# Expert outputs added to the residual in DRAM by the scatter, and three reorderings in two attentions

### Which function is being tuned?

```python
x = x + _L0_xattn_ref(_layernorm(x), ctx, ctx, ...)  # 16 heads of 16; l2-normalised queries and keys; out + Qp, layernorm
x = x + _L0_ffn_ref(_layernorm(x), ...)              # mixture of 8 experts, top 2, beside a dense path
x = x + _L1_xattn_ref(_layernorm(x), ctx, ...)       # 16 heads of 64, 375 keys
x = x + _L1_ffn_ref(_layernorm(x), ...)
# the mixture:
vals, idx = jax.lax.top_k(gp, 2); vals = vals / jnp.sum(vals)
h = relu(einsum('td,edf->tef', t, W1) + b1); eo = einsum('tef,efd->ted', h, W2) + b2
moe = einsum('te,ted->td', cw, eo)                   # cw: the two gates of a token
dense = relu(x @ D1 + d1b) @ D2 + d2b
return rp[..., 0:1] * moe + rp[..., 1:2] * dense
```

### Which lines change?

Experts: the row that travels with a token now carries its gate beside its number. VectorE scales a block's output by that column, and the scatter adds it to the token's row in DRAM, where the residual has been stored before. The padding rows of a block go to 128 separate rows (an iota in `zeros`), not to one. Behind the loop the residual is fetched once and only measured. First attention's heads: the normalising of batch b + 3 stands ahead of the residual of batch b - 1, and the loop is written out. Second attention: the transposed probabilities have 8 buffers, the value products come two heads later, at even heads behind the scores, and the projection with them.

```diff
-        g.zeros = sbuf(g, stack, "zeros", [P, D + 1])
+        g.zeros = sbuf(g, stack, "zeros", [P, D + 2])
...
+            nc.gpsimd.iota(g.zeros[:, D:D + 1].bitcast(mybir.dt.uint32), pattern=[[0, 1]], base=0, channel_multiplier=1,
...
 def attention0_heads
-            for b in range(2):
-                body(b, b, True, True)
-            with eng.Fori(1, HALF // 2 - 1) as turn:
...
+            for b in range(HALF):
+                body(b, b % 2, b + 1 < HALF, b + 2 < HALF)
...
+                    norm(2)
...
-                    if ahead2:
-                        norm(b + 2)
                     if past(b):
                         copy_out(b - 1)
...
                         o_lo(b - 1)
+                    if b + 3 < HALF:
+                        norm(b + 3)
+                    if past(b):
                         residual(b - 1)
...
 def experts
+                sp.wait_ge(s["added"], BATCH)
+                sp.dma_start(m.tokens, xs[:, :, :]).then_inc(s["kept"], 16)
...
-                    for k in range(TOP):
-                        tokens = m.outs[1 + k * TOK:1 + (k + 1) * TOK, :].rearrange("(q b) d -> q b d", b=BATCH)
-                        sp.dma_start(gathered[:, k, some, :], tokens[:, some, :]).then_inc(s["fetched"][c], 16)
+                    sp.dma_start(xs[:, some, :], m.tokens[:, some, :]).then_inc(s["fetched"][c], 16)
...
+                pool.wait_ge(s["kept"], 16)
...
-                    nc.gpsimd.indirect_dma_start(m.outs, bass.IndirectOffsetOnAxis(dest[u][:, :], 0), out_t[u][:, :],
-                                                 None).then_inc(s["stored"][u], 16)
+                    nc.gpsimd.indirect_dma_start(m.outs, bass.IndirectOffsetOnAxis(dest[u][:, 0:1].bitcast(mybir.dt.uint32), 0),
+                                                 out_t[u][:, :], None, compute_op=ALU.add).then_inc(s["stored"][u], 16)
...
-                                           ALU.mult, ALU.add).then_inc(s["b_out"], 1)
+                                           ALU.mult, ALU.add).then_inc(s["b_full"], 1)
+                    dve.wait_ge(s["b_full"], j + 1)
+                    dve.wait_ge(s["b_dest"], 2 * j + 3 - int(is_last(j)))
+                    v.tensor_scalar(out_t[u][:, :], out_t[u][:, :], dest[u][:, 1:2], None, ALU.mult).then_inc(s["b_out"], 1)
...
-                    for k in range(TOP):
-                        wait(dve, s["combined"], TOP * b + k)
-                        v.scalar_tensor_tensor(xs[:, b, :], gathered[:, k, b, :], m.gate[k][:, b:b + 1], xs[:, b, :],
-                                               ALU.mult, ALU.add).then_inc(s["combined"], 1)
...
+                    v.bn_stats(g.stats[:, b, :], xs[:, b, :]).then_inc(s["measured"], 1)
...
 def attention1
-        P_BUFS, T_BUFS = 8, 4
+        P_BUFS = T_BUFS = 8
...
-        Y_AT, EXPS_AHEAD = 4, 3
+        Y_AT, EXPS_AHEAD = 6, 3
...
+                        if h % 2 == 0 and h >= 4:
+                            values(b, u, (h - 4) // 2)
+                        elif h % 2 == 0 and not (isinstance(b, int) and b == 0):
+                            values(b - 1, 1 - u, HPAIRS - 2 + h // 2)
...
-                        if h % 2 and h > 1:
-                            values(b, u, (h - 3) // 2)
-                        elif h == 1 and not (isinstance(b, int) and b == 0):
-                            values(b - 1, 1 - u, HPAIRS - 1)
...
-                    wait(act, s["pv"], b * HPAIRS + h // 2 - 1)
+                    wait(act, s["pv"], b * HPAIRS + h // 2 - 3)
...
-                        if h == 9:
+                        if h == 11:
                             o_hi(b, 0)
-                        if h == 1 and not (isinstance(b, int) and b == 0):
+                        if h == 3 and not (isinstance(b, int) and b == 0):
                             o_hi(b - 1, 1)
```

More of the change, by code:

```diff
@@ L180, in _ @@
             pool.wait_ge(s_ident, 3)
+            nc.gpsimd.iota(g.zeros[:, D:D + 1].bitcast(mybir.dt.uint32), pattern=[[0, 1]], base=0, channel_multiplier=1,
+                           allow_small_or_imprecise_dtypes=True).then_inc(s_ident, 1)
+            pool.wait_ge(s_ident, 4)
 def splitter(g, name, s_w, splits):
@@ L1024, in mixture_buffers @@
     m.table = sbuf(g, where, "m_table", [NQ, BLOCKS], mybir.dt.int32)
-    m.rows = nc.dram_tensor("m_rows", (BLOCKS * P, D + 1), F32).ap()
-    m.outs = nc.dram_tensor("m_outs", (1 + TOP * TOK, D), F32).ap()
-    m.xn = sbuf(g, where, "m_xn", [P, BATCH, D + 1])
+    m.rows = nc.dram_tensor("m_rows", (BLOCKS * P, D + 2), F32).ap()
+    m.outs = nc.dram_tensor("m_outs", (P + TOK, D), F32).ap()
+    m.tokens = m.outs[P:P + TOK, :].rearrange("(q b) d -> q b d", b=BATCH)
+    m.xn = sbuf(g, where, "m_xn", [P, BATCH, D + 2])
     m.out_t = [sbuf(g, where, f"m_out{u}", [P, D]) for u in range(2)]
@@ L1045, in mixture_buffers @@
     zero.sem, zero.loads = g.sem("m_zeroed"), [
-        (m.rows.rearrange("(r p) d -> p r d", p=P), g.zeros[:, :].unsqueeze(1).broadcast_to([P, BLOCKS, D + 1]))]
+        (m.rows.rearrange("(r p) d -> p r d", p=P), g.zeros[:, :].unsqueeze(1).broadcast_to([P, BLOCKS, D + 2]))]
     m.zeroed = zero.sem
@@ L1303, in experts @@
     names = ("up", "relu", "h_hi", "h_lo", "down", "biased", "added", "scattered",
-             "b_transposed", "b_x_hi", "b_x_lo", "b_up", "b_relu", "b_hi", "b_lo", "b_down", "b_out", "b_dest", "numbered", "combined", "measured", "passed", "b2")
+             "b_transposed", "b_x_hi", "b_x_lo", "b_up", "b_relu", "b_hi", "b_lo", "b_down", "b_full", "b_out", "b_dest", "numbered", "kept", "measured", "passed", "b2")
     s = {n: g.sem("m_" + n) for n in names}
@@ L1321, in experts @@
         room = lambda first, n: flat[:, first * D:(first + n) * D]
-        xb = [flat[:, 2 * i * D:2 * i * D + D + 1] for i in range(2)]
+        xb = [flat[:, 2 * i * D:2 * i * D + D + 2] for i in range(2)]
         br = [room(4 + 2 * i, 2) for i in range(2)]
@@ L1326, in experts @@
         number = m.xn[0:NQ, :, D:D + 1].bitcast(mybir.dt.uint32)
[L1327 to L1331, removed]
+        share = m.xn[0:NQ, :, D + 1]
+        dests = flat[:, D + 4:D + 4 + 2 * BLOCKS].rearrange("p (j n) -> p j n", n=2)
+        dest = [flat[:, D + 128 + 2 * i:D + 130 + 2 * i] for i in range(2)]
         rest = 2 * QUARTER + 2 * PIECE
@@ L1445, in _ @@
                     wait(pool, s["scattered"], k * BATCH * 16)
-                    nc.gpsimd.iota(number, pattern=[[1, BATCH]], base=1 + k * TOK, channel_multiplier=BATCH,
-                                   allow_small_or_imprecise_dtypes=True).then_inc(s["numbered"], 1)
-                    pool.wait_ge(s["numbered"], k + 1)
+                    if k == 0:
+                        nc.gpsimd.iota(number, pattern=[[1, BATCH]], base=P, channel_multiplier=BATCH,
+                                       allow_small_or_imprecise_dtypes=True).then_inc(s["numbered"], 1)
+                    nc.gpsimd.tensor_copy(share, m.gate[k][:, :]).then_inc(s["numbered"], 1)
+                    pool.wait_ge(s["numbered"], k + 2)
                     for b in range(BATCH):
@@ L1641, in rows_lo @@
                     dve.wait_ge(s["b_x_hi"], j + 1)
-                    v.tensor_copy(dests[:, one(j)], xb[u][:, D:D + 1].bitcast(mybir.dt.uint32)).then_inc(s["b_dest"], 1)
+                    v.tensor_copy(dests[:, one(j), :].bitcast(mybir.dt.uint32),
+                                  xb[u][:, D:D + 2].unsqueeze(1).bitcast(mybir.dt.uint32)).then_inc(s["b_dest"], 1)
                     v.tensor_tensor(xbT[u][1][:, :, :], psum[:, B_T + u, 0:D].rearrange("p (k t) -> p k t", k=DK),
@@ L1652, in output @@
                         dve.wait_ge(s["stored"][u], (j - u) * 8)
-                    v.tensor_copy(dest[u][:, :], dests[:, one(j)]).then_inc(s["b_dest"], 1)
+                    v.tensor_copy(dest[u].unsqueeze(1).bitcast(mybir.dt.uint32),
+                                  dests[:, one(j), :].bitcast(mybir.dt.uint32)).then_inc(s["b_dest"], 1)
                     v.scalar_tensor_tensor(out_t[u][:, :], psum[:, B_DOWN + u, 0:D], UNSCALE, b2[:, bass.ds(e * D, D)],
-                                           ALU.mult, ALU.add).then_inc(s["b_out"], 1)
+                                           ALU.mult, ALU.add).then_inc(s["b_full"], 1)
+                    dve.wait_ge(s["b_full"], j + 1)
+                    dve.wait_ge(s["b_dest"], 2 * j + 3 - int(is_last(j)))
+                    v.tensor_scalar(out_t[u][:, :], out_t[u][:, :], dest[u][:, 1:2], None, ALU.mult).then_inc(s["b_out"], 1)
                 def body(j, u):
@@ L1682, in _ @@
                 for b in range(BATCH):
-                    dve.wait_ge(s["fetched"][b // CB], 16 * TOP)
-                    for k in range(TOP):
-                        wait(dve, s["combined"], TOP * b + k)
-                        v.scalar_tensor_tensor(xs[:, b, :], gathered[:, k, b, :], m.gate[k][:, b:b + 1], xs[:, b, :],
-                                               ALU.mult, ALU.add).then_inc(s["combined"], 1)
```

(13 more changed lines are left out.)

### What did one profiled run look like?

How to read it: one execution, slowest core, us unless ns; L and a number is a source line. 1 busy time by engine, 2 the same in 40 slices (tenths; PEclk the granted TensorE clock), 3 DMA queues, 4 the chain that set the end, 5 groups by cost and what they waited for, 6 DMA issues and landing times. The chain is left out here.

```text
span 1484.6 us, 35373 instructions
## 1 busy us (share of the span) xinstructions
PE 1243.3 (84%) x12272; PEld 928.7 (63%) x12273; DVE 985.7 (66%) x2202; ACT 797.8 (54%) x2034; POOL 250.7 (17%) x263
## 2 busy tenths in 40 slices
PE   2978679836788999994289999999999999986785
PEld 2645445525787888883257777777777777763565
DVE  5834373467885655554767777777777777756998
ACT  2565337634685444441345555555555555556885
POOL 0244224440540111111100000000000000000133
PEclk9979888976999999997599999999999999996887
DMA  8411211111685755554400000000000000001000
GB/s 234 104 36 40 89 33 31 40 37 36 199 247 182 261 216 212 216 214 140 137 22 12 12 12 11 10 10 10 10 10 10 10 10 0 1 1 61 1 25 25
DMA packets 52314, 110.25 MB, mean 74 GB/s; under 512 B 5786, under 2 KB 28068, under 8 KB 51732
## 3 DMA queue, kind: packets, MB, share of 16 engines
q1 hardware_dynamic: 49012, 100.84, 21.2%
q0 software_dynamic: 3216, 8.28, 1.6%
HBM read 50.78 MB, written 14.71 MB: 44 GB/s over the span
## 5 line engine op out<-in xcount | busy, mean ns | idle before, releaser
L1982 ACT ACTIVATE a_pT<-psum 125x336 f32<-125x336 f32 x256 | 115.1, 450 | 145.2 <-PE psum L1897 145.0
L2031 DVE TENSOR_REDUCE a_max<-psum 112x2 f32<-112x750 f32 x128 | 119.9, 937 | 65.3 <-PE psum L1886 65.3
L1974 ACT ACTIVATE a_p<-psum,a_max 112x375 f32<-112x375 f32 x256 | 146.4, 572 | 8.0 <-DVE a_max L2031 6.9
L1584 ACT ACTIVATE m_xn<-psum,m_b 128x128 f32<-128x128 f32 x280 | 79.9, 368 | 119.8 <-PE psum L1511 116.0
L1897 PE MATMUL psum<-ident,a_p 112*125 112x112 f32 x768 | 137.1, 287 | 6.1 <-DVE a_p L2041 4.6
L1897 PEld LDWEIGHTS psum<-ident,a_p 112*125 112x125 f32 x768 | 110.1, 188 | 36.0 <-DVE a_p L2041 7.6
L2041 DVE TENSOR_SCALAR a_p<-a_p,a_recips 112x375 f32<-112x375 f32 x256 | 112.2, 440 | 5.0
L1813 POOL TENSOR_TENSOR a_base<-xs,a_bo 112x256 f32<-112x256 f32 x16 | 13.6, 853 | 529.7 <-DVE xs L2058 529.7
L841 ACT ACTIVATE a0h_p<-psum 125x896 f32<-125x896 f32 x96 | 86.4, 923 | 29.3 <-PE psum L931 29.0
L1967 ACT ACTIVATE a_kT_hi<-psum 128x375 f16<-128x375 f32 x128 | 62.1, 486 | 73.7 <-PE psum L1869 73.7
L1911 PE MATMUL psum<-a_pT,a_v 125*64 125x112 f32 x1536 | 101.7, 268 | 0.0
(11 more groups left out here) (303 smaller groups left out, 3796.7 us busy)
## 6 DMA issues: line engine op xcount, KB each, us to landing
m_raw<-m_w_in SPq DMA_DIRECT2D x64, 256.0 KB, 3.7
m_raw<-m_w_hi SPq DMA_DIRECT2D x18, 512.0 KB
m_raw<-m_w_lo SPq DMA_DIRECT2D x18, 512.0 KB
xT_hi<-m_w_hi SPq DMA_DIRECT2D x17, 512.0 KB, 2.9
xT_lo<-m_w_lo SPq DMA_DIRECT2D x17, 512.0 KB, 3.9
a0h_vb<-a_v SPq DMA_DIRECT2D x16, 421.9 KB
a0kv_ctx<-ctx_in SPq DMA_DIRECT2D x16, 375.0 KB, 7.5
a_ctx<-ctx_in SPq DMA_DIRECT2D x16, 375.0 KB, 3.0
```

What stands on the lines that cost most here:

```text
L1584: last = nc.scalar.activation(br[half][:, f * P:(f + 1) * P], psum[:, 2 * u + half, f * P:(f + 1) * P], ACT.Relu, bias=m.b1[:, e, half * H ...
L1974: nc.scalar.activation(pf[h % P_BUFS][:, :], psum[0:NQ, h % 4, 0:NK], ACT.Exp, bias=neg_max[h // 2 % 4][:, h % 2:h % 2 + 1], accum_out=sum ...
L1982: nc.scalar.activation(pT[h % T_BUFS][:, :], ps_pt, ACT.Copy).then_inc(s["p_out"], 1)
L2031: v.tensor_reduce(neg_max[h // 2 % 4][:, :], psum[0:NQ, first:first + 2, 0:NK], AX.X, ALU.max, negate=True).then_inc(s["max"], 1)
```

### What were the times without the change?

| what | value |
|---|---|
| median of 3 runs | 1487.53 us (1484.63 to 1490.49) |
| the profiled execution's own time / its span | 1486.37 / 1484.6 us |
| TensorE busy in the span | 1243.3 us (84%) |
| VectorE busy | 985.7 us (66%) |
| ScalarE busy | 797.8 us (54%) |
| GpSimd busy | 250.7 us (17%) |
| mean granted TensorE clock | 0.921 |
| chain that ended last, VectorE's share | 5% |

### What did the forecast say?

It took TensorE to bound the block loop and second attention, VectorE alone the stretch behind the loop, and key waits the first attention: 1487.5 - 14 - 13 = about 1460 us, 8 times in 10 between 1446 and 1478.

### Did it help?

New time over old: 0.983, so faster.

The changed kernel takes 1462.11 us (median; 1459.63 to 1462.6), against 1486.42 us for the kernel before beside it: a ratio of 0.983, 95% interval 0.981 to 0.985, or 24.3 us less. The profiled execution took 1462.6 us, its span is 1460.9 us.

The account below looks back on a forecast made before the run.

Parts of the forecast that it names:

- Experts, 14 us predicted: Experts' block loop and the stretch behind it: end 16 us earlier, less 2 us of costs, so minus 14 us.
- 16 us from the stretch behind the loop: Behind the experts' loop: half the bytes to fetch and only statistics left, so the end comes near 699, 16 us earlier.
- 2 us for the store of the residual and a slower scatter: Experts' loop: storing the residual early and a slower scatter were charged 2 us against the 16 us gain.
- First attention, 13 us predicted: First attention: normalising moved ahead of the residual's wait removes most of 18 us of TensorE waits; minus 13 us.
- the other ten (18 us): First attention: ten of TensorE's 12 waits for normalised keys, 18 us, follow from normalising behind the residual's wait; most goes.
- waits for the exponentials: First attention: some of the removed 18 us of waits was expected to come back as these, leaving minus 13 us.
- Second attention, 0 predicted: Second attention: TensorE busy in all of 450 us, later value products take no work off; small loss or gain equally likely.
- The feared loss: Second attention: odd heads have less work to cover the copy of the transposed probabilities; a small loss possible, term 0.
- The way to slower: Experts' loop: at 8 us from adding scatter to fetch, each block grows 2 us, 70 us in all, about 1530 us; slower 0.07.

### Why the prediction held in its sum, and where it missed

**Main cause.** The change was forecast to take 27 us off and took 24.3. Behind the last expert block, where nothing overlaps, 32 weighted sums on VectorE and half of a fetch are gone: from the last block's output to the last statistics it took 31.9 us before and 17.1 us after. With the experts' part alone put back the stretch took 32.0 us again and the kernel 1475.2 us instead of 1462.1: 13.1 of the 24.3 us. With the first attention's heads put back it took 1471.7 us (9.6 us), with the second attention put back 1464.4 us (2.3 us). These add up to 25 us, so the parts hardly touch each other.

**Experts, 14 us predicted: 13.1 measured.** The forecast took 16 us from the stretch behind the loop and charged 2 us for the store of the residual and a slower scatter. The stretch gave 14.9 us, because the fetch starts later than assumed: the last scatter, which waits for the one before, starts 2.84 us behind its block's output instead of 1.79, and its issue to the fetch takes 3.73 us instead of 3.12. The loop gave back 2.4 us by the trace. Both come mostly from the addition: with a scatter that overwrites, the loop took 201.0 instead of 202.6 us and the stretch behind it 13.9 instead of 17.1.

**First attention, 13 us predicted: 9.6 measured; here a step failed.** The forecast counted 27 us in 12 waits of TensorE for normalised keys, took the longest of each half (9.0 us) as those that stay, and the other ten (18 us) as removable. After the change four waits of 16.9 us are left: each half fills its pipeline with two batches before the loop, and both waits of that fill stay. Only eight waits, 10.1 us, were there to remove. The count and the longest of a group do not tell how many of its members belong to the fill; the timeline would have. A second point was not priced, the written-out loop. With the normalising put back behind the residual but the loop still written out the kernel took 1468.4 us, so by the kernel's time the order brought 6.3 of the 9.6 us and the written-out loop 3.2. By TensorE's waits for the keys (27.0 us with both put back, 22.0 with the normalising alone, 16.9 with neither) it is 5.1 and 5.0, so the split is known only roughly. The expectation that part of the wait would return as waits for the exponentials was not needed to explain the rest: the lead at the end of the heads is 9.2 us, close to the 10.1 us of waits that went.

**Second attention, 0 predicted: 2.3 us measured, at the edge of what the runs tell apart.** The forecast read from a TensorE busy in all of 450 us that a new order can take nothing off. From the first to the last maxima it took 561.7 us without and 557.8 us with the new order. But a stretch that shows as busy throughout was not full: in 490 us of it the kernel before started 4541 products, the changed one 4595, with less busy time (485 us). "Busy" counts a product until its modelled end, so small gaps between products need not show. In the kernel before, values stood between a piece and the next transposes; now they stand between the scores and a piece. Which gap shrank by that was not singled out; most batches in the middle take 35.7 to 35.8 us instead of 36.23. The feared loss, transposes that wait for the copy of the transposed probabilities, did not come (one wait of 0.6 us). Some of the 3.8 us goes again in the drain, where the new order leaves twelve more value products.

**The way to slower** that the forecast named was a scatter so slow that each block waits for it: 8 us instead of 3.1 from its issue to the fetch behind it. It took 3.7. The adding scatter lands 3.9 us (median) after its issue, with blocks 6 us apart, so it fits: GpSimd waited for the scatter before in two of 35 blocks.

That 27 us come so close to 24.3 is partly luck: the heads were taken 3.4 us too high and the second attention 2.3 too low, and these errors cancel in part.

### What carries over to other kernels?

A stretch behind a loop in which one engine works alone can be worth nearly its full length: here moving its sums into transfers that the loop hides paid 13 us, though each block now does more. Before a group of waits is taken as a gain, separate the fill of the pipeline from its steady state, by the timeline; here four of twelve waits held 16.9 of 27 us. And in a software pipeline an operation that nothing holds should not stand behind one that waits: the keys behind the residual cost TensorE 0.8 us in a batch with the loop written out, 1.25 us with the hardware loop.

### What did the runs show of the hardware?

An indirect scatter of 128 rows of 1 KB that adds costs more than one that overwrites: 1.55 instead of 0.96 us on GpSimd, 3.9 instead of 2.4 us to landing. The software queue's line of the page shows one difference, with the addition and without (packets, MB, share of 16 engines):

```profile
q0 software_dynamic: 6576, 8.29, 3.6%
```

```profile
q0 software_dynamic: 3216, 8.29, 1.5%
```

In both, 1536 packets belong to the sorting of the rows ahead of the loop. That leaves 144 packets for a scatter that adds and 48 for one that overwrites, three times as many for the same megabytes counted. The Trainium skill, "DMA: Bandwidth & Descriptors", section Rules for kernel authors, says that an accumulating DMA reads its destination and writes it later, and that one should wait for the earlier DMA's semaphore. The kernel waits so, and the 2.52 us ahead of the last scatter are that wait; no run here left it out.

VectorE's casts of 128 x 512 values took 0.43 us in every one of 70 cases before (0.426 to 0.428), and up to 0.76 us beside the adding scatter; on the timeline of after the long cast lies inside GpSimd's scatter:

```profile
602.39 1.54 POOL L1463 DMA_INDIRECT m_outs<-m_out,m_xn  x1 [4.58 <-DVE m_out L1665]
602.91 0.75 DVE L1672 CAST m_h_hi<-m_xn 128x512 f16<-128x512 f32 x1 [1.26 <-issue]
```

The Trainium skill, "SBUF — State Buffer", section Who interferes with whom, names casts among the VectorE operations that can take the port pair it shares with GpSimd, one engine blocking the other. The traces agree in part: with the overwriting scatter, 0.96 us long, the mean cast is 0.431 us, with the adding one 0.506 us, and all 27 casts above 0.45 us lie beside a scatter. But 5 of the 32 casts beside an adding scatter and 16 of the 18 beside an overwriting one took 0.43 us, and the long cast shown ends before its scatter does.

TensorE's clock fell in the drain of the second attention in one run and not in another (the second attention put back, and the kernel before), for the same products: 0.77 granted on average (part of the stretch at 1.2 GHz, the rest at 2.4) against 1.00. In the first of them twelve value products took 1.39 us instead of 0.80. TensorE had waited 0.63 us between small groups of products before, but it did so in the other run too, which kept its clock; what decided it is not shown. The lower clock cost 2.6 us, more than the 2.3 us that putting the second attention back changed in the kernel's time.
